# The last layer norm in five unequal groups, the last two shared by ScalarE and VectorE, with all stores issued by SyncE

**Profile.** One profiled execution on the slowest core, in us unless ns is written; L12 is line 12 of the kernel. 1 busy time (PEld: TensorE's weight loads), 2 busy tenths in 40 slices (PEclk: granted clock), 3 DMA queues, 4 the chain that ended last, 5 costly groups with the idle time before them and its releaser, 6 DMA issues. The chain is left out here.

```text
span 1110.7 us, 23478 instructions
## 1 busy us (share of the span) xinstructions
PE 937.1 (84%) x7449; PEld 795.0 (72%) x7449; DVE 591.7 (53%) x1501; ACT 571.2 (51%) x1137; POOL 474.6 (43%) x688
## 2 busy tenths in 40 slices
PE   5779999898999999898504999999989999999920
PEld 4456776576767677575303999999989999999920
DVE  4765767576776767475323435453554543544424
ACT  3335565554655465456304556565655655655505
POOL 4524143426162543322335454455444455454424
PEclk9789999999999999899856999999999999999975
DMA  6926363644436262633405325242442322222346
GB/s 148 202 88 149 81 170 63 150 116 103 134 92 174 63 165 49 153 96 91 147 12 150 96 45 120 38 119 47 116 109 46 77 48 43 43 47 39 48 103 218
DMA packets 73241, 110.98 MB, mean 100 GB/s; under 512 B 10720, under 2 KB 56224, under 8 KB 69984
## 3 DMA queue, kind: packets, MB, share of 16 engines
q1 hardware_dynamic: 51728, 85.29, 29.4%
q0 software_dynamic: 17296, 20.79, 11.6%
q10 hardware_dynamic: 4160, 4.19, 1.1%
HBM read 67.29 MB, written 40.70 MB: 97 GB/s over the span
## 5 line engine op out<-in xcount | busy, mean ns | idle before, releaser
L925 DVE TENSOR_REDUCE mx<-sm 128x1 f32<-128x512 f32 (+2 forms) x384 | 178.5, 505 | 71.7 <-PE sm L1319 71.0
L764 ACT ACTIVATE probs<-st 128x512 f32<-128x512 f32 x320 | 184.5, 599 | 62.4 <-PE st L1332 53.8
L1797 ACT ACTIVATE hT<-ph,b_s 128x256 f32<-128x256 f32 x296 | 124.7, 475 | 131.1 <-PE ph L1732 130.9
L1746 PE MATMUL py<-w_hi,hT_hi 128*128 128x256 f32 x592 | 170.9, 289 | 15.1 <-issue 12.0
L1865 DVE TENSOR_TENSOR hT_lo<-hT,hT_hi 128x512 fp32r<-128x512 f32 x148 | 102.2, 691 | 148.0 <-ACT hT_hi L1800 148.0
L1732 PE MATMUL ph<-xT_hi,w_hi 128*128 128x256 f32 x592 | 169.4, 286 | 3.0 <-DVE xT_lo L1844 3.0
L1732 PE MATMUL ph<-xT_lo,w_hi 128*128 128x256 f32 x592 | 169.1, 286 | 0.0
L1732 PE MATMUL ph<-xT_hi,w_lo 128*128 128x256 f32 x592 | 169.0, 285 | 0.0
L1746 PE MATMUL py<-w_hi,hT_lo 128*128 128x256 f32 x592 | 168.0, 284 | 0.0
L1746 PE MATMUL py<-w_lo,hT_hi 128*128 128x256 f32 x592 | 167.8, 283 | 0.0
L1683 POOL DMA_INDIRECT acc<-ys,idx_a x80 | 130.6, 1632 | 58.4 <-issue 53.6
(11 more groups left out here) (235 smaller groups left out, 1704.9 us busy)
## 6 DMA issues: line engine op xcount, KB each, us to landing
scratch_qk<-early SPq DMA_DIRECT2D x32, 512.0 KB, 4.4
early<-in_w SPq DMA_DIRECT2D x16, 1024.0 KB, 5.5
qs<-scratch_qk SPq DMA_DIRECT2D x32, 256.0 KB, 3.7
ks<-scratch_qk SPq DMA_DIRECT2D x32, 256.0 KB, 5.3
early<-in_x SPq DMA_DIRECT2D x8, 512.0 KB, 5.3
qs<-scratch_qk SPq DMA_DIRECT2D x32, 128.0 KB, 4.4
ks<-scratch_qk SPq DMA_DIRECT2D x32, 128.0 KB, 4.6
xb<-in_x SPq DMA_DIRECT2D x8, 512.0 KB, 4.8
```

The lines of the kernel that those rows point to most:

```text
L764: nc.scalar.activation(probs[:, q, JOBS * (pair % 2) + j, :], st[n % ST_BANKS][:, :], ACT.Exp).then_inc(st_free, 1)
L925: ins = nc.vector.tensor_reduce(mx[:, 2 * pair + a, t:t + 1], bank[:, at:at + cols], AX.X, ALU.max)
L1746: ins = nc.tensor.matmul(py[h][:, 0:D], lhs[:, f, cols], rhs[e % 2][:, f, :], start=(f == 0 and n == 0), stop=(f == FC - 1 and n == 2))
L1797: nc.scalar.activation(hT[:, f, :], ph[i][:, f % 2, :], ACT.Relu, bias=b1_s[:, e, f:f + 1], scale=1.0).then_inc(h_ready, 1)
```

**Timings so far.**

| | us |
|---|---|
| time, median of 3 runs | 1114.6 (1114.15 to 1115.07) |
| time of the profiled execution | 1112.48 |
| its span in the profile | 1110.7 |
| last matmul of the experts ends | about 1064.3 |
| first load of the last norm issued | 1074.54 |
| last ACTIVATE of the last norm ends | 1105.74 |

**Task.**

```python
def _layernorm(x, axis=-1, eps=1e-05):
    m = jnp.mean(x, axis=axis, keepdims=True)
    v = jnp.var(x, axis=axis, keepdims=True)
    return (x - m) / jnp.sqrt(v + eps)

x = _layernorm(x + attn(x, ...))      # x: (8, 512, 256) float32
x = _layernorm(x + ffn(x, ...))       # ffn: the best 2 of 8 experts for each token
```

**Patch.** The groups have 4, 8, 8, 8 and 4 tiles instead of four times 8. ScalarE normalises all tiles of the first three groups; of the last two it normalises half, and VectorE the other half with `tensor_scalar`, after it has done the statistics of all groups. ScalarE issues no DMA any more: SyncE waits for a group's tiles and issues its store, and waits for the stores at the end. The statistics have a buffer for each group. GpSimd's part is as before.

```diff
-    GB = 2
-    GT = GB * NT
-    GROUPS = B // GB
+    BATCHES = (1, 2, 2, 2, 1)
+    GROUPS = len(BATCHES)
+    TILES = [n * NT for n in BATCHES]
+    AHEAD = [sum(BATCHES[:g]) for g in range(GROUPS)]
+    ON_ACT = [n if g < GROUPS - 2 else n // 2 for g, n in enumerate(TILES)]
...
         @block.sync
         def _(sp):
             for g in range(GROUPS):
-                sp.dma_start(a[g][:, :, :], acc[g * GB * N:(g + 1) * GB * N, :].rearrange("(t p) d -> p t d", p=P)
+                first = AHEAD[g] * N
+                sp.dma_start(a[g][:, :, :], acc[first:first + TILES[g] * P, :].rearrange("(t p) d -> p t d", p=P)
                              ).then_inc(a_in[g], 16)
+            for g in range(GROUPS):
+                sp.wait_ge(y_act, sum(ON_ACT[:g + 1]))
+                if ON_ACT[g] < TILES[g]:
+                    sp.wait_ge(y_dve, sum(TILES[:g + 1]) - sum(ON_ACT[:g + 1]))
+                sp.dma_start(out[AHEAD[g]:AHEAD[g] + BATCHES[g], :, :].rearrange("a (t p) d -> p (a t) d", p=P),
+                             y[g][:, :, :]).then_inc(y_out, 16)
+            sp.wait_ge(y_out, 16 * GROUPS)
 
         @block.scalar
         def _(act):
             for g in range(GROUPS):
                 act.wait_ge(shift_ready, g + 1)
-                for t in range(GT):
+                for t in range(ON_ACT[g]):
                     nc.scalar.activation(y[g][:, t, :], a[g][:, t, :], ACT.Identity, bias=shift[g][:, t:t + 1],
-                                         scale=rs[g][:, t:t + 1]).then_inc(y_ready, 1)
-                act.wait_ge(y_ready, GT * (g + 1))
-                act.dma_start(out[GB * g:GB * (g + 1), :, :].rearrange("a (t p) d -> p (a t) d", p=P), y[g][:, :, :]
-                              ).then_inc(y_out, 16)
-            act.wait_ge(y_out, 16 * GROUPS)
+                                         scale=rs[g][:, t:t + 1]).then_inc(y_act, 1)
 
         @block.vector
         def _(dve):
             for g in range(GROUPS):
...
+            for g in range(GROUPS):
+                if ON_ACT[g] < TILES[g]:
+                    dve.wait_ge(shift_ready, g + 1)
+                for t in range(ON_ACT[g], TILES[g]):
+                    nc.vector.tensor_scalar(y[g][:, t, :], a[g][:, t, :], rs[g][:, t:t + 1], shift[g][:, t:t + 1],
+                                            ALU.mult, ALU.add).then_inc(y_dve, 1)
```

More of the change, by code:

```diff
@@ L1933, in sem @@
             return ctx.enter_context(nc.semaphore(name))
[L1935 to L1941, removed]
+        a = [sb(f"a4{i}", [P, TILES[i], D]) for i in range(GROUPS)]
+        y = [sb(f"y4{i}", [P, TILES[i], D]) for i in range(GROUPS)]
+        st6 = [sb(f"st64{i}", [P, TILES[i], 6]) for i in range(GROUPS)]
+        mv = [sb(f"mv4{i}", [P, TILES[i], 2]) for i in range(GROUPS)]
+        rs = [sb(f"rs4{i}", [P, TILES[i]]) for i in range(GROUPS)]
+        shift = [sb(f"shift4{i}", [P, TILES[i]]) for i in range(GROUPS)]
+        rt = [sb(f"rt4{i}", [P, 2, TILES[i]]) for i in range(GROUPS)]
         a_in = [sem(f"a_in{i}") for i in range(GROUPS)]
         rs_step = [sem(f"rs_step{i}") for i in range(GROUPS)]
-        stats_step, shift_ready, y_ready, y_out = sem("stats_step"), sem("shift_ready4"), sem("y_ready4"), sem("y_out")
+        stats_step, shift_ready = sem("stats_step"), sem("shift_ready4")
+        y_act, y_dve, y_out = sem("y_act"), sem("y_dve"), sem("y_out")
         block = ctx.enter_context(nc.Block())
@@ L1967, in _ @@
             for g in range(GROUPS):
+                done = 2 * sum(TILES[:g])
                 dve.wait_ge(a_in[g], 16)
[L1969 to L1974, removed]
-                guess(nc, dve, mv[g][:, :, 1], rs[g][:, :], [rt[g][:, k, :] for k in range(2)], rs_step[g], 0)
+                for t in range(TILES[g]):
+                    nc.vector.bn_stats(st6[g][:, t, :], a[g][:, t, :]).then_inc(stats_step, 1)
+                dve.wait_ge(stats_step, done + TILES[g])
+                for t in range(TILES[g]):
+                    nc.vector.bn_aggr(mv[g][:, t, :], st6[g][:, t, :]).then_inc(stats_step, 1)
+                dve.wait_ge(stats_step, done + 2 * TILES[g])
+                guess(nc, dve, mv[g][:, :, 1], rs[g][:, :], [rt[g][:, k, :] for k in range(2)], rs_step[g], 0)
+            for g in range(GROUPS):
[4 more added lines that the diff above has]
+                                            ALU.mult, ALU.add).then_inc(y_dve, 1)
         @block.gpsimd
```

**Predicted.** In the last norm ScalarE was the limit before; afterwards GpSimd's chains and then queued stores set the end, 1107.1 against 1110.7: 3.6 us less, 1111.0 us, with small delays 1111.2 us, range 1110.1 to 1113.0.

**After the run.** Run time stayed within half a per cent, down by 0.37%.

| | before | after |
|---|---|---|
| time, median of 17 runs each | 1114.71 us | 1110.94 us |
| ratio | | 0.9963, 95% interval 0.9947 to 0.9979 |
| span of the profiled execution | 1110.7 us | 1109.3 us |
| first load of the last norm issued | 1074.54 us | 1076.88 us |
| from there to the end of the span ("the norm") | 36.2 us | 32.4 us |

The change is faster by 3.8 us in the medians; by the interval, the gain lies between 2.3 and 5.9 us. The two spans differ by only 1.4 us, because the work ahead of the norm, whose code is the same, happened to take 2.3 us more in the profiled execution of after. So the norm is read by itself, from the issue of its first load: 36.2 us before, 32.4 us after, 3.7 us less. The spans are given to 0.1 us, so a difference of two such lengths is good to about 0.1 us.

What follows compares the result with a forecast made beforehand.

Steps and rivals of the forecast that it cites:

- The early start: Last norm, first group of 4 tiles: ScalarE starts near 1084.9, 3.2 us sooner, but soon waits for GpSimd's 3.9 us chains.
- guess of group two ready: Last norm: group two lands near 1081.6, its statistics end at 1085.5, and four back-to-back GpSimd chains follow.
- This step: End of last norm: stores queue, data of groups three to five runs 1098.6 to 1106.1; span ends 1107.1, 3.6 us less.
- The small delays: Last norm: two waits and VectorE running beside GpSimd raise the forecast from 1111.0 to 1111.2 us.
- The forecast's bad case: Last norm: slow sync-queue issues, 2.5 us for each of last two stores, chain slowed 1 us: 1117 us; slower 0.04.

**Why the prediction was right.**

The prediction was 1111.2 us (1110.1 to 1113.0), 80% for faster; the kernel takes 1110.94 us against 1114.71. It was right in its direction and in the mechanism, and the size came out inside the range. That the whole time is within 0.3 us of the forecast is in part luck, as the interval of the gain is 2.3 to 5.9 us; the steps of the norm, read in the traces, are the firmer test.

**The main cause.** The norm is a pipeline at the end of the kernel with nothing beside it, and became 3.7 us shorter (36.2 to 32.4 us from the first load's issue to the end). Two things end earlier: the last tiles are computed 3.3 us sooner (27.9 and not 31.2 us), and behind them lies half a megabyte of store instead of one (1.5 us of data less). These two don't add up: 1.1 us of them is given back, because the last store now waits for the ones ahead of it. The end of the norm is now the third group's store: issued at 23.0 us, its data starts 0.9 us later, the data of the last three stores takes 7.7 us, and the span ends 0.8 us behind it. Three kernels with only a part of the change divide the 3.7 us: moving the stores alone to SyncE saved 1.9 us, the unequal groups alone 1.6 us, both together 2.7 us, and the sharing with VectorE on top of both another 1.0 us. The parts depend on their order, since each uses up some of the same room.

**What set the end before: ScalarE.** The prediction said that ScalarE was the limit, with four groups of 4.05 us and three gaps of 0.45 us for its own store issues. With the stores alone moved, ScalarE ran its 32 tiles in 15.8 us without a gap, where it had taken 17.6 us, and the norm was 1.9 us shorter. The three gaps are 1.4 us of this; most of the rest is that neighbouring tiles overlap by 0.09 us in an unbroken run and not across a gap.

**The early start is worth little by itself.** The prediction said that ScalarE would start 3.2 us earlier and then wait, since GpSimd's chain of 14 small dependent operations takes 3.9 us whatever the size of the group. It started 3.2 us earlier and waited 2.56 us. Groups of 4 tiles and of 8 tiles took GpSimd the same 0.20 us for most operations, and 3.9 us for the chain. With the unequal groups alone, ScalarE ended only 0.6 us sooner; the other 1.0 us of the 1.6 came from the smaller last store.

**The dates of the pipeline.** In us from the first load's issue:

| | predicted | measured |
|---|---|---|
| ScalarE starts | 10.4 | 10.4 |
| guess of group two ready | 11.0 | 11.0 |
| shifts of groups two to five | 15.0, 18.9, 22.8, 26.8 | 15.0, 18.9, 22.8, 26.8 |
| last tiles end | 27.9 | 27.9 |
| data of the last three stores | 24.1 to 31.6 | 23.9 to 31.6 |
| end of the span | 32.6 | 32.4 |

The predicted dates come from the rates of before: 350 GB/s for loads and stores, 0.34 us a tile for the statistics, 3.9 us a chain, 0.51 us a tile on ScalarE, 1.0 us from a store's issue to its data and 0.95 us from its last data to the end.

**The end is set by the stores' data.** This step made the forecast 3.6 us, and not the 4.8 that the last tile and the half store would give together. In the trace the last three stores (2.5 MB) are one stretch of 7.7 us without a gap. The chain of waits and the list of waits name GpSimd's shift instead. To tell them apart, two of the last group's three refinements were left out: its store was issued 1.9 us earlier and landed 6.1 us after its issue instead of 4.2, and the norm took 32.5 us, as long as with them (32.4). In the changed kernel the last store's data starts at 1107.0 (the end of data at 1108.5 less 1.5 us for half a megabyte), and could have started at about 1105.8, 1.0 us behind its issue: about 1.2 us of slack.

**Why the sharing gives 1.0 us and not 3.** VectorE takes six of ScalarE's tiles, 3 us of its work. The fourth group is complete 2.0 us earlier by this, but its store's data then waits 1.1 us for the third group's (5.6 us from issue to landing, against 4.5 without the sharing), and in the last group ScalarE waits for the shift anyway. Without the sharing the norm took 33.4 us.

**Why moving the issues helps though the data is the limit.** A store issue stopped ScalarE for 0.46 us between groups, which delays the next group's store. With the whole change but the stores issued by ScalarE, the norm took 33.3 us, 0.9 more. The third group's store was issued 0.80 us later there: 0.56 us is ScalarE's break (the gap and the lost overlap), and 0.24 is a load that landed later in that execution. The last tile ended only 0.24 us later, so the end followed the third group's store. By the Trainium skill ("DMA: Bandwidth & Descriptors", section "Issuing engines are not separate DMA queues") DMAs of all issuing engines run on the same 16 DMA engines, and only the sequencer's time to issue is saved. The traces agree: about 348 GB/s with either issuer.

**The small delays.** The prediction put 0.2 us on two waits and on VectorE running beside GpSimd. GpSimd's chain for the last group took 0.2 us longer than without the sharing, but this lies inside the 1.2 us of slack. So this term did not reach the end: the norm took 32.4 us, where the sum without it had 32.6.

**The forecast's bad case** (1117 us) had slow issues on the sync queue, 2.5 us for each of the last two stores, and a chain slowed by 1 us. A store's issue took 0.37 us there, and the chain lost 0.2. Only where the last store was issued 1.0 us behind the fourth, with two of the last group's refinements left out, did its issue take 0.71 us.

**What one pair of executions shows.** It would not have shown the size of the gain. The same code ahead of the norm reached the first load anywhere from 1073.7 to 1077.5 us in seven traces; the gain shows in 17 runs of each kernel, or in the norm read by itself.

**What to carry to other kernels.**

In the tail of a kernel, cost a new grouping stage by stage with the rates of the old trace, and give the stores a row of their own: when groups finish closer together than a store's data takes, the last computed tile is no longer the end, and speeding it up buys nothing. A chain of waits that stops at the last computing engine can hide this; look at the DMA rate in short slices up to the last byte, and at each store's time from issue to landing. A first group made small only helps as far as the stage with a cost independent of group size allows.

**What was not expected of the hardware.**

Most of GpSimd's small operations took 0.20 us beside VectorE's `bn_stats` (the shift 0.22 to 0.26), but several took 0.23 to 0.26 us while VectorE ran its `tensor_scalar` on 128x256 tiles. The same stretch with the sharing and without it, first with:

```profile
1099.68 1.38 DVE L1985 TENSOR_SCALAR y<-a,rs,shift 128x256 f32<-128x256 f32 x4 [1.69 <-POOL shift L2005]
1099.89 0.26 POOL L1997 TENSOR_TENSOR rt<-rt 128x4 f32<-128x4 f32 x1
1100.24 0.23 POOL L1999 TENSOR_SCALAR rt<-rt 128x4 f32<-128x4 f32 x1
1100.55 0.24 POOL L2001 TENSOR_TENSOR rs<-rs,rt 128x4 f32<-128x4 f32 x1
...
1103.44 0.22 POOL L2005 TENSOR_SCALAR shift<-rt 128x4 f32<-128x4 f32 x1
```

and without:

```profile
1098.58 0.20 POOL L1997 TENSOR_TENSOR rt<-rt 128x4 f32<-128x4 f32 x1
1098.86 0.20 POOL L1999 TENSOR_SCALAR rt<-rt 128x4 f32<-128x4 f32 x1
1099.15 0.20 POOL L2001 TENSOR_TENSOR rs<-rs,rt 128x4 f32<-128x4 f32 x1
...
1101.94 0.22 POOL L2005 TENSOR_SCALAR shift<-rt 128x4 f32<-128x4 f32 x1
```

From one shift to the next it is 4.03 us with and 3.84 us without (from 1098.10), so the sharing costs GpSimd 0.19 us. The Trainium skill ("SBUF — State Buffer", section "Who interferes with whom") says that a pair of SBUF ports which VectorE and GpSimd share is the only contention between engines. That VectorE's work lengthens GpSimd's fits it; whether this `tensor_scalar` holds that pair no run here shows, and an operation of GpSimd that is held off for one whole of VectorE's (0.41 us) is not seen: the longest grew by 0.06 us. VectorE's `tensor_scalar` took 409 ns here; the one on 128x256 elements in the experts' stage took 348 ns. That one multiplies by one scalar, this one multiplies by one and adds another; whether this makes the difference no run here shows.
